# One packed constant array, a table copy in rows of 2,912 bytes, and wide additions issued in two halves

### What is the reference?

```python
def _L0(h):  return segment_sum(h[src] * edge_weight[:, None], dst)
def _L1(h):                                      # gate, types and node_vec
    gate = silu(edge_attr @ W1.T + b1) @ W2.T + b2 + adapt_logit(emb, type[src], type[dst])
    mj = node_vec[dst]
    agg = segment_sum(gate * h[dst] * (cw * mj)[:, None], src) / clip(segment_sum(mj, src), 1e-8)
    return _layernorm(h + agg) * gamma + beta
def _L2(h):  return segment_sum(edge_weight[:, None] * h[dst], src) @ weight + bias
def _L3(h):  return segment_sum((h @ W)[src] * norm[:, None], dst) + b   # edges and self loops
x = _layernorm(x + _L0(x))                       # x: 100000 x 48 f32, 25000 edges
x = _layernorm(x + _L1(x))
x = _layernorm(x + _L2(x))
x = _layernorm(x + _L3(x))
```

### What does the change do?

The sixteen loads of constants become one load of an array of 128 rows by 860 columns (3,440 bytes a row) that the host lays out; the clearing of `wide2` and `wide3` goes, and the wait for `s_built` moves from SyncE to TensorE's first gate product. The table copy is described in rows of 14 table rows (2,912 bytes) in place of 49 (10,192 bytes). The planner's `COPIED` goes from 88 to 78 us and its `COPY_PULL` from 2.7 to 1.3 us, so the fixed orders of layer 0 are worked out anew. The additions of 672 columns in `rescale` (bulk, layer 2) and in the bulk `sum` of layer 3 are issued as two of 336 columns.

```diff
-COPIED, COPY_PULL = 88.0, 2.7
+COPIED, COPY_PULL = 78.0, 1.3
...
             sync.dma_start(dst_i[:, :], dst_tiles).then_inc(s_dst, 16)
-            const(ew[:, :], weight_tiles)
-            sync.wait_ge(s_built, 1)
-            for to, of in ((gamma_b, gamma), (beta_b, beta), (bias2_b, bias2), (bias3_b, bias3)):
-                const(to[:, :], of.rearrange("(a d) -> a d", a=1).to_broadcast([P, D]))
-            const(w1_sb[:, :], w1_t)
...
-            for to, of in ((wide2, weight2), (wide3, weight3)):
-                for k in range(2):
-                    const(to[k * D:k * D + D, k * D:k * D + D], of)
+            sync.dma_start(consts[:, :], constants).then_inc(s_const, 16)
...
-            act.wait_ge(s_const, 16 * CONSTS)
+            act.wait_ge(s_const, 16)
             for k in range(COPIES):
-                first, n, b = (NODES // 8 * k, NODES // 8, 49) if k < 8 else (NODES, DUMP, 32)
+                first, n, b = (NODES // 8 * k, NODES // 8, COPY_ROWS) if k < 8 else (NODES, DUMP, 8)
                 to, of = (t[first:first + n, :].rearrange("(a b) w -> a (b w)", b=b) for t in (table, nodes))
-                act.dma_start(to, of).then_inc(s_copied, 16)
+                act.dma_start(to, of, max_dma_last_dim=b * LOW * 4).then_inc(s_copied, 16)
...
+            def in_two(issue):
+                issue(slice(0, HALF))
+                return issue(slice(HALF, C))
...
-                dve.tensor_tensor(dev, dev, row, ALU.add).then_inc(ready, 1)
+                    in_two(lambda h: dve.tensor_tensor(dev[:, h, :], dev[:, h, :], row[:, h, :], ALU.add)).then_inc(ready, 1)
...
-                        step(dve.tensor_tensor(dev, row[:, :, 0:D], row[:, :, AGG:W2], ALU.add))
-                        dve.tensor_tensor(dev, dev, row[:, :, W2:W3], ALU.add).then_inc(b_dev[u], 1)
+                        step(in_two(lambda h: dve.tensor_tensor(dev[:, h, :], row[:, h, 0:D], row[:, h, AGG:W2], ALU.add)))
+                        in_two(lambda h: dve.tensor_tensor(dev[:, h, :], dev[:, h, :], row[:, h, W2:W3], ALU.add)).then_inc(b_dev[u], 1)
```

More of the change, by code:

```diff
@@ L1 @@
+import itertools
 import math
@@ L35 @@
 WIDTHS = (LOW, LOW, W, W3)
-COPIES = 9
-CONSTS = 16
+COPIES, COPY_ROWS = 9, 14
+BLOCK_OF = {"gamma": (P, D), "beta": (P, D), "bias2": (P, D), "bias3": (P, D), "w1": (R, D), "b1": (D, 1), "w2": (D + 1, D),
+            "emb": (TYPES, EMB), "emb_t": (EMB, TYPES), "adapt": (EMB, EMB), "wide2": (2 * D, 2 * D), "wide3": (2 * D, 2 * D),
+            "weight": (P, TILES)}
+FIRST_OF = dict(zip(BLOCK_OF, itertools.accumulate([0] + [n for _, n in BLOCK_OF.values()])))
+CONST_COLUMNS = sum(n for _, n in BLOCK_OF.values())
 assert NODES >= N + EDGES - E and EDGES >= E and BATCH == 2 * GROUP and STAGED % 2 == 0
@@ L437, with graph_layers @@
 BULK_SECOND = before(BUFFERS, [(0, 1, 0, 1)[n // CHUNKS] for n in range(4 * CHUNKS)])
-def graph_layers(nc, nodes, src_rows, dst_rows, src_tiles, dst_tiles, attr_t, weight_tiles,
-                 w1_t, b1, w2_t, b2, emb, emb_t, adapt_t, gamma, beta, weight2, bias2, weight3, bias3, out):
+def graph_layers(nc, nodes, src_rows, dst_rows, src_tiles, dst_tiles, attr_t, constants, out):
     f32, i32, bf16 = mybir.dt.float32, mybir.dt.int32, mybir.dt.bfloat16
@@ L483, in graph_layers, with block_of @@
         zero1 = sb("zero1", [P, 1])
[L484 to L493, removed]
+        consts = sb("consts", [P, CONST_COLUMNS])
+        def block_of(name):
+            partitions, n = BLOCK_OF[name]
+            return consts[0:partitions, FIRST_OF[name]:FIRST_OF[name] + n]
+        gamma_b, beta_b, bias2_b, bias3_b = block_of("gamma"), block_of("beta"), block_of("bias2"), block_of("bias3")
+        w1_sb, b1_sb, w2_sb = block_of("w1"), block_of("b1"), block_of("w2")
+        emb_sb, embt_sb, adapt_sb = block_of("emb"), block_of("emb_t"), block_of("adapt")
+        wide2, wide3, ew = block_of("wide2"), block_of("wide3"), block_of("weight")
         adapted = sb("adapted", [TYPES, EMB])
@@ L497, in graph_layers @@
         adapted_parts = sb("adapted_parts", [TYPES, 3, EMB], bf16)
-        wide2 = sb("wide2", [2 * D, 2 * D])
-        wide3 = sb("wide3", [2 * D, 2 * D])
         wide_gamma = sb("wide_gamma", [2 * D + 1, 2 * D])
@@ L507, in graph_layers @@
         dst_f = sb("dst_f", [P, TILES])
-        ew = sb("ew", [P, TILES])
         cw = sb("cw", [P, TILES])
@@ L588, in graph_layers @@
         s_const = sem("const_loaded")
-        s_built = sem("const_built")
+        s_built = sem("hidden_ones_built")
         s_iota = sem("iota_made")
@@ L637, in _ @@
         def _(sync):
[L638 to L642, removed]
             sync.dma_start(src_i[:, :], src_tiles).then_inc(s_src, 16)
             sync.dma_start(dst_i[:, :], dst_tiles).then_inc(s_dst, 16)
-            const(ew[:, :], weight_tiles)
-            sync.wait_ge(s_built, 1)
-            for to, of in ((gamma_b, gamma), (beta_b, beta), (bias2_b, bias2), (bias3_b, bias3)):
-                const(to[:, :], of.rearrange("(a d) -> a d", a=1).to_broadcast([P, D]))
-            const(w1_sb[:, :], w1_t)
[L651 to L656, removed]
-            for to, of in ((wide2, weight2), (wide3, weight3)):
-                for k in range(2):
-                    const(to[k * D:k * D + D, k * D:k * D + D], of)
-            assert n[0] == CONSTS
+            sync.dma_start(consts[:, :], constants).then_inc(s_const, 16)
             def begin(layer, j):
@@ L986, in _ @@
         def _(pe):
-            pe.wait_ge(s_const, 16 * CONSTS)
+            pe.wait_ge(s_const, 16)
             pe.wait_ge(s_iota, 1)
@@ L1006, in gate @@
                         pe.wait_ge(s_gate, w)
+                    else:
+                        pe.wait_ge(s_built, 1)
                     for k in range(HALF):
@@ L1166, in split_keys @@
                 dve.tensor_scalar(bits[:, side, :, :], bits_i, 2.0, -1.0, ALU.mult, ALU.add).then_inc(s_bits, 1)
-            dve.memset(wide2[:, :], 0.0)
-            dve.memset(wide3[:, :], 0.0)
             step(dve.memset(zeros[:, :], 0.0))
@@ L1189, in _ @@
             step(dve.tensor_copy(iota_ps, type_iota[:, :]))
-            dve.wait_ge(s_const, 16 * CONSTS)
+            dve.wait_ge(s_const, 16)
             dve.tensor_scalar(cw[:, :], ew[:, :], 6.0, None, ALU.min).then_inc(s_ready, 1)
@@ L1262, in rescale @@
                     dve.wait_ge(*free)
+                    dve.tensor_tensor(dev, dev, row, ALU.add).then_inc(ready, 1)
                 else:
                     step(ins)
-                dve.tensor_tensor(dev, dev, row, ALU.add).then_inc(ready, 1)
+                    in_two(lambda h: dve.tensor_tensor(dev[:, h, :], dev[:, h, :], row[:, h, :], ALU.add)).then_inc(ready, 1)
             def edge(layer, b, stage):
@@ L1461, with place @@
     nodes[:N, TYPE] = np.asarray(node_type_119).view(np.float32)
+    constants = np.zeros((P, CONST_COLUMNS), np.float32)
+    def place(name, a, row=0, column=0):
+        a = np.asarray(a)
+        first = FIRST_OF[name] + column
+        constants[row:row + (P if a.ndim == 1 else a.shape[0]), first:first + a.shape[-1]] = a
+    for name, a in (("gamma", L1_gnn_gamma), ("beta", L1_gnn_beta), ("bias2", L2_gnn_bias), ("bias3", L3_gnn_b)):
+        place(name, a)
+    place("w1", np.asarray(L1_gnn_W1).T)
+    place("b1", np.asarray(L1_gnn_b1)[:, None])
+    place("w2", np.asarray(L1_gnn_W2).T)
+    place("w2", np.asarray(L1_gnn_b2)[None, :], row=D)
+    place("emb", L1_gnn_emb)
+    place("emb_t", np.asarray(L1_gnn_emb).T)
+    place("adapt", np.asarray(L1_gnn_adaptW).T)
+    for k in range(2):
+        place("wide2", L2_gnn_weight, k * D, k * D)
+        place("wide3", L3_gnn_W, k * D, k * D)
+    place("weight", tiles(padded(np.asarray(edge_weight), EDGES)))
     arrays = {
@@ L1465 @@
         "src_tiles": tiles(src), "dst_tiles": tiles(dst),
-        "attr_t": t(padded(np.asarray(edge_attr_40), EDGES).T), "weight_tiles": tiles(padded(np.asarray(edge_weight), EDGES)),
-        "w1_t": t(np.asarray(L1_gnn_W1).T), "b1": np.asarray(L1_gnn_b1), "w2_t": t(np.asarray(L1_gnn_W2).T),
-        "b2": np.asarray(L1_gnn_b2), "emb": np.asarray(L1_gnn_emb), "emb_t": t(np.asarray(L1_gnn_emb).T),
-        "adapt_t": t(np.asarray(L1_gnn_adaptW).T), "gamma": np.asarray(L1_gnn_gamma), "beta": np.asarray(L1_gnn_beta),
-        "weight2": np.asarray(L2_gnn_weight), "bias2": np.asarray(L2_gnn_bias),
-        "weight3": np.asarray(L3_gnn_W), "bias3": np.asarray(L3_gnn_b),
+        "attr_t": t(padded(np.asarray(edge_attr_40), EDGES).T),
+        "constants": constants,
     }
```

### What did one profiled run look like?

The page is one execution under the profiler, slowest core; times in us unless marked ns, Lnnn a source line. Parts: engine busy times, 40 slices in busy tenths (PEclk is TensorE's granted clock), DMA queues, the critical chain, the costliest instruction groups (busy, mean ns, idle before and its releaser), DMA issues. The chain is left out here.

```text
span 2807.1 us, 41001 instructions
## 1 busy us (share of the span) xinstructions
PE 1818.3 (65%) x14520; PEld 1258.2 (45%) x14520; DVE 1591.0 (57%) x3210; ACT 1358.6 (48%) x2634; POOL 2042.2 (73%) x1582
## 2 busy tenths in 40 slices
PE   5678888887654445453587877787667776676400
PEld 2444544443332222232475756566455565565300
DVE  3221111112656565666597877788556666666499
ACT  4444444444554444453465655566445444444243
POOL 7688888876777777777788888887678888787500
PEclk9975555555555555555565566566565555555555
DMA  8644554454666666666599988989755565565499
GB/s 288 162 99 84 119 110 92 97 106 122 197 202 174 190 159 192 180 177 177 108 119 106 135 106 112 117 124 111 150 160 147 152 158 143 151 162 145 94 401 371
DMA packets 384293, 434.99 MB, mean 155 GB/s; under 512 B 266730, under 2 KB 293162, under 8 KB 383578
## 3 DMA queue, kind: packets, MB, share of 16 engines
q1 hardware_dynamic: 86874, 271.57, 28.6%
q0 software_dynamic: 137984, 49.47, 22.2%
q10 hardware_dynamic: 159232, 111.32, 15.6%
HBM read 224.78 MB, written 228.40 MB: 161 GB/s over the span
## 5 line engine op out<-in xcount | busy, mean ns | idle before, releaser
L888 ACT ACTIVATE same<-ps,less 128x512 bf16<-128x512 f32 (+1 forms) x686 | 425.1, 651 | 101.9 <-PE ps L1067 85.2
L1067 PE MATMUL ps<-key_bits 17*128 17x512 bf16 (+3 forms) x784 | 342.5, 506 | 199.0 <-ACT same L888 98.8
L796 POOL DMA_INDIRECT sums<-to_add,src_to x196 | 312.0, 1592 | 115.1 <-issue 92.4
L1026 PE MATMUL ps<-parts,same 128*128 128x49 bf16 (+1 forms) x5880 | 268.0, 214 | 173.4 <-ACT parts L927 111.2
L796 POOL DMA_INDIRECT sums<-to_add,dst_to x196 | 320.3, 1634 | 82.0 <-issue 68.5
L796 POOL DMA_INDIRECT table<-to_add,dst_to x196 | 313.9, 1601 | 73.1 <-issue 61.6
L796 POOL DMA_INDIRECT table<-to_add,src_to x196 | 312.6, 1595 | 74.2 <-issue 57.3
L1026 PEld LDWEIGHTS ps<-parts,same 128*128 128x128 bf16 x5880 | 256.4, 118 | 204.5 <-ACT parts L927 118.5
L1103 PE MATMUL ps<-wide,turned 96*128 96x96 f32 x1176 | 259.1, 403 | 66.8 <-ACT turned L862 51.1
L1103 PEld LDWEIGHTS ps<-wide,turned 96*128 96x128 f32 x1176 | 240.3, 307 | 95.7 <-ACT turned L862 75.2
L771 POOL DMA_INDIRECT rows<-nodes,src_i x196 | 194.8, 994 | 77.8 <-issue 52.7
(11 more groups left out here) (168 smaller groups left out, 3543.2 us busy)
## 6 DMA issues: line engine op xcount, KB each, us to landing
table<-bulk_rows SPq DMA_DIRECT2D x56, 1015.0 KB
bulk_rows<-table SPq DMA_DIRECT2D x56, 1015.0 KB
table<-nodes ACTq DMA_DIRECT2D x8, 2548.0 KB
bulk_rows<-table SPq DMA_DIRECT2D x56, 364.0 KB
sums<-bulk_rows SPq DMA_DIRECT2D x56, 343.0 KB
bulk_rows<-sums SPq DMA_DIRECT2D x56, 343.0 KB
table<-bout ACTq DMA_DIRECT2D x56, 343.0 KB, 9.8
sums<-bulk_rows SPq DMA_DIRECT2D x56, 336.0 KB
```

What stands on the lines that cost most here:

```text
L796: pool.indirect_dma_start(out=to, out_offset=bass.IndirectOffsetOnAxis(ap=key[:, t:t + 1], axis=0), in_=to_add[:, gg % STAGED, k * width:( ...
L888: act.activation(same[:, gg % SAME, first:first + n], filled[:, 0:n], ACT.Relu, bias=less_16[:, :]).then_inc(s_emptied, 1)
L1026: last = pe.matmul(ps_sum[:, to * width:(to + 1) * width], lhsT=same[:, gg % SAME, first:first + P], rhs=parts[:, g % RING * GROUP + of, k ...
L1067: last = pe.matmul(to[:, at:at + n], lhsT=key_bits[:, gg % 2, j * P:(j + 1) * P], rhs=key_bits[:, gg % 2, 0:n], start=True, stop=True)
```

### What were the times without the change?

| what | value |
|---|---|
| median of three runs | 2806.2 us |
| profiled execution: time, span | 2808.94 us, 2807.1 us |
| POOL, PE, DVE, ACT busy | 2042.2, 1818.3, 1591.0, 1358.6 us |
| layer 0: first addition, first pull of layer 1 | 95.26, 667.65 us |
| layers 1 to 3: first additions | 700.70, 1391.37, 2021.47 us |
| last addition over; last stage ends | 2651.4, 2807.1 us |
| TensorE's granted clock, 10 to 110 us; 110 to 690 us | 1.00; 0.56 |
| GB/s from 20 to 70 us (the table copy) | 331 to 337 |
| GB/s from 2640 to 2807 us (chunk rows of 2,688 bytes) | 350 |
| POOL issue of one pull, one addition, each with the 0.30 us before it | 1.25, 1.87 us |

### Did it help?

Run time went down by 0.55%.

The changed kernel takes 2790.96 us (median of five runs, 2789.71 to 2794.23) beside 2806.2 us for the kernel before, a ratio of 0.9945 with a 95% interval of 0.9934 to 0.9957: 15 us less. The profiled execution has a span of 2792.5 us.

A forecast was written before the change was run, and what follows sets the result against it. The prediction took layer 0 as one long GpSimd queue, held around its start by the table copy, with each layer waiting for the last addition before. 2806 - 14 - 3 = 2789 us, between 2776 and 2802 us.

The forecast's parts named there:

- 14 us from the start of layer 0: Layer 0: first addition earlier by 13 to 17 us, or 18.4 us of stalls mostly gone; about 14 us saved.
- The copy starts about 5 us earlier: Start of layer 0: one 0.44 MB constants load lands near 6 us, so the table copy starts about 5 us earlier.
- Rows of 2.9 KB should take no longer than the 68 us of before: Table copy, layer 0: at 331 to 350 GB/s short rows take no longer than 68 us, ending near 74 us.
- the feared 220 GB/s: Strongest way to end slower: 2.9 KB packets at about 220 GB/s, copy ends past 100 us, about 2812 us; slower 0.07.
- the 78 to 82 us of the forecast: Layer 0: GpSimd's first addition, at 95.26 us before, was to come at 78 to 82 us.
- Shorter copy packets let gathers through sooner: Layer 0: gathered rows, landing slowly behind the copy, get through sooner; helps bring the first addition to 78 to 82 us.
- The new plan puts fewer pulls ahead of the first addition: GpSimd's order in layer 0: fewer than 62 pulls ahead of the first addition, helping bring it to 78 to 82 us.
- The 62 of the forecast: Layer 0: pulls the planned order was said to put ahead of the first addition, 16 us after the copy's end.
- The stalls that it named: Layer 0: GpSimd stands 10.22 and 8.18 us for a free row buffer, because gathered rows land slowly; 18.4 us mostly gone.
- All of it is passed on: Layer 0 onward: the whole 14 us reaches the total, as each layer waits for the previous layer's last addition.
- Halves win back some 3 us: Layer 3: if two-SBUF-operand additions of 0.863 us hold up GpSimd's issue of additions, halves save some 3 us.
- The 8 us to be won: GpSimd's issue of additions averages 1.634 us in layer 3 against 1.592 in layer 1, 8 us in all.

### Why was the prediction right and its reasons were not?

The forecast was 2789 us, made of 14 us from the start of layer 0 and 3 us from the divided additions. Measured were 2790.96 us. The number holds by luck, since two errors cancel: layer 0 gave nothing (its end came 2.2 us later), and the later layers gave 16.8 us where 3 were forecast.

**The main causes of the 15 us, each measured by itself on the kernel before or the changed one.** New fixed orders: with the planner's two numbers alone the kernel took 0.9941 of before, 16.6 us less. Halved additions: alone 0.9969, 8.7 us less. One load of constants: alone 0.9991, 2.5 us less and within what can't be told from nothing. Together 27.8 us; the changed kernel with long copy rows measured 26.9, so the parts add up as closely as intervals of 3 to 5 us to either side can tell. The short rows issued by ScalarE then cost 11.5 us (0.9945 with them, 0.9904 without), which leaves 15.4.

**"The copy starts about 5 us earlier": right.** It was issued at 5.60 in place of 10.69 us.

**"Rows of 2.9 KB should take no longer than the 68 us of before": wrong, and what it left out failed worst.** From first issue to SyncE's first dependent write took 73.5 us, and the 5 us of earlier start were gone. The rate did hold for most of it (329 GB/s from 10 to 60 us, so the feared 220 GB/s, a figure that no row of before gave, did not come), but from 72 to 78 us it was 194, 113 and 94 GB/s with the DMA engines 0.56 to 0.35 busy. The copy issued by SyncE ends in the same way; why stays open. The step put the issuing engine's time at nothing. Nine DMAs took ScalarE 5.89 us to issue when they moved in packets of 40,768 bytes, and 54.49 us in packets of 2,912 bytes, and ScalarE's work in layer 0 stands in the same program order. Issuing the same short rows from SyncE, which had nothing else to do, made the kernel 18 us faster than the changed one (0.9881 of before) and brought the first addition to 80.1 us, within the 78 to 82 us of the forecast.

**"Shorter copy packets let gathers through sooner": right, but unused.** With the copies on SyncE the rows of the third batch of edges were multiplied at 39.65 us, with long rows at 73 us. The page "DMA: Bandwidth & Descriptors" of the Trainium skill, section "Queues, rings and completion order", says that each DMA engine takes turns between its queues one packet at a time; these two times agree with that in direction, as a packet of the copy took 1.9 us on average at 40,768 bytes and 0.14 us at 2,912. In the changed kernel the rows landed as early (20 tiles by 38.6 us), but ScalarE's stall hid it, because no message was made before 63.41 us.

**"The new plan puts fewer pulls ahead of the first addition": wrong.** GpSimd's fixed order in layer 0 did not change at all: 54 tile pulls before and after. The 62 of the forecast was no count of the pulls issued. The stalls that it named were read as DMA rows landing late. The 10.22 us one was: its message waited 8.12 us for rows. The 8.18 us one was not: the message of the next batch stood in VectorE's order behind key steps that wait for ScalarE, and ran at 91.13 us with its rows already there. Moving that single entry forward took 8.7 us off the kernel before (0.9969).

**"All of it is passed on": right.** Where a kernel's first addition came earlier, the first pull of layer 1 did too: with the new numbers alone 7.6 and 12.5 us earlier, with the copies on SyncE (against the changed kernel) 17.8 and 22.3 us. What brings the 4 to 5 us more at the end of the layer than at its start isn't shown.

**"Halves win back some 3 us": right in kind, a third of the size.** The 8 us to be won were taken from the averages of additions in layers 3 and 1. But pulls are stretched as well, and layer 2 has such an addition too. Summed over both kinds of issue, the stretch was 18.9 us in layer 3 and 12.1 in layer 2, and fell to 12.0 and 7.0 with halves. GpSimd's issues are the long chain of a layer, so these 12.0 us count for the most part: 8.7 us measured (4.2 to 13.5), and 9.8 us by the mean lengths of both layers over eight profiled executions. VectorE paid 0.07 us an addition, off the path, as forecast.

### What carries over to other kernels?

A DMA described in more and shorter rows can hold the engine that issues it for nearly as long as the transfer runs (54.5 of 73.5 us here); put it on an engine with nothing to do in that time, and look at the issue's own duration and at the packets' size in the trace, not at the rate alone. A VectorE instruction with two SBUF inputs can hold up a GpSimd DMA issue for nearly its own length (0.71 of 0.86 us here); where GpSimd's issues are the long chain, two halves hold it up for less. When an engine waits for a buffer, follow the wait to the instruction that frees it and ask what stands before that instruction in its engine's order: one entry behind the wrong wait cost 8.7 us. When a gain agrees with the forecast, still compare it stage by stage; here the total agreed and the stages did not.

### What did the runs show of the hardware?

Issuing one copy of 2,548 KB took 0.602 to 0.671 us in the kernel before, where it moved as 64 packets of 40,768 bytes, and at most 0.954 us in the other kernels that move it so. With 896 packets of 2,912 bytes the nine issues (the ninth is small) took 0.619 to 10.342 us on ScalarE, with a median of 7.886, and 0.602 to 15.219 us on SyncE, with a median of 8.461. The first two passed in 1.3 us and the later ones stood while the copy ran, which would fit a queue that holds only so many packets; where that limit lies was not tried.

A VectorE instruction with both inputs in SBUF and a GpSimd DMA issue keep each other out, and which begins first decides who waits. In layer 3 of the kernel before, the 39 issues that began with 0.20 to 0.88 us of a 672-column addition (0.86 us) to go were all lengthened, by that rest less 0.04 to 0.13 us, up to 0.71 us. The five that began 0.02 to 0.04 us after the addition were not, and the addition took 0.91 to 0.93 us instead. The lengthened issues of layers 2 and 3 lost 0.41 us on average to additions of 672 columns (58 issues) and 0.23 us to halves of 336 (40 issues, changed kernel). The page "SBUF — State Buffer" of the Trainium skill, section "SBUF: two separate sides", says that a VectorE instruction with two SBUF inputs and a GpSimd instruction that reads SBUF exclude each other from a shared pair of ports, and that the one that starts first keeps it for the whole instruction. The trace agrees in which instructions do it (0 of 217 issues lengthened beside others) and for VectorE's whole instruction. It differs for GpSimd's: 50 times in layers 2 and 3 such an addition began 0.10 to 0.90 us into an issue, and it took its usual 0.86 us, so an issue keeps VectorE out only at its start.
